# The last tiles' VectorE work on ScalarE and GpSimd, and group 0's products ahead of group 1's convolution, in a macaron block with a state-space layer

## The edit

VectorE's `h_act` of tiles 37 and 38 goes to GpSimd, which reads a copy of up that ScalarE makes; ScalarE also does the `y_copy` of tiles 35 to 38. VectorE's `setup` moves from tile 36 to tile 5, TensorE's `setup` from behind the last down product to ahead of it in layer 0, and ten dummy matmuls behind it go. The reciprocal root for group 0 of the middle layer goes from GpSimd to ScalarE, as exp(-0.5 ln v). The constant that GpSimd added to all of x at once is added a group at a time at state 6 of each group's scans. Group 0's products with W_xproj and W_dt come ahead of group 1's convolution, the silus of groups 1 to 3 and the gate product of group 1 come behind the first two scans, and all low rows are merged ahead of the high ones.

```diff
+GIVEN = 2
+GIVEN_H, GIVEN_Y = NT - GIVEN, NT - GIVEN - DOWN_AFTER
-POOL_DELTA_AT, POOL_GATE_AT = 11, 12
+POOL_CONSTANT_AT, POOL_DELTA_AT, POOL_GATE_AT = 6, 11, 12
+def given(i, start):
+    return isinstance(i, int) and i >= start
+        up_rows = scaled[:].rearrange("p s c d -> p s (c d)")
...
+                def h_act(t):                                    # GpSimd
+                    slot = t % UNROLL
+                    pool.wait_ge(up_copied, l * GIVEN + t - GIVEN_H + 1)
+                    pool.wait_ge(hact_done, 2 * (t0 + t))
+                    pool.wait_ge(down_done, t0 + t - H_SLOTS + 1)
+                    for i, half in enumerate(HALVES):
+                        pool.wait_ge(gelu_done, 2 * (t0 + t) + i + 1)
+                        pool.tensor_tensor(hact[:, slot % H_SLOTS, half], up_rows[:, (t - GIVEN_H) % 2, half],
+                                           gelu[:, slot % 2, half], ALU.mult).then_inc(hact_done, 1)
...
+                    if t - PUT_AFTER == GIVEN_Y - 1:
+                        h_act(GIVEN_H)
+                    if t - PUT_AFTER == GIVEN_Y + 1:
+                        h_act(GIVEN_H + 1)
...
-                rsqrt(1, 0)
-                pool.tensor_tensor(x[:], x[:], spread(out_c[:], 1, [P, C, D]), ALU.add).then_inc(cb_added, 1)
-                pool.wait_ge(cb_added, 1)
+                def add_constant(q):
+                    rows = x[:, bass.ds(q * GC, GC), :]
+                    pool.tensor_tensor(rows, rows, spread(out_c[:], 1, [P, GC, D]), ALU.add).then_inc(cb_added, 1)
...
+                    if n == POOL_CONSTANT_AT:
+                        add_constant(q)
...
+                def up_copy(t, slot):                            # ScalarE
+                    act.wait_ge(up_done, t0 + t + 1)
+                    nc.scalar.copy(up_rows[:, t - GIVEN_H, :], ps[:, UP_BANK[slot % 2], :]).then_inc(up_copied, 1)
+                def y_copy(t, slot):
+                    r = slot % RING
+                    act.wait_ge(down_done, t0 + t + 1)
+                    act.wait_ge(y_ready, t0 + t)
+                    act.wait_ge(scattered[r], (l * PER_SLOT[r] + t // RING) * 16)
+                    nc.scalar.copy(ysb[:, r, :], ps[:, RESULT_BANK[slot % 2], 0:D]).then_inc(y_ready, 1)
...
                     act_gelu(i, slot)
+                    if given(i, GIVEN_H):
+                        up_copy(i, slot)
+                    for lag in lags_of_step(i):
+                        if given(i, GIVEN_Y + lag):
+                            y_copy(i - lag, slot - lag)
...
+                def root(g):
+                    act.wait_ge(var_ready, GROUPS + g + 1)
+                    nc.scalar.activation(log_var[:], var_e[:, grp(g)], ACT.Ln).then_inc(act_order, 1)
+                    order[0] += 1
+                    act.wait_ge(act_order, order[0])
+                    nc.scalar.activation(rstd[:, grp(g)], log_var[:], ACT.Exp, scale=-0.5).then_inc(rstd_ready, 1)
...
+                last_copy(0)
+                root(0)
                 act.wait_ge(router_mm, 1)
                 nc.scalar.copy(turned_out[:], ps[:, SETUP_BANK[0], 0:2 * P]).then_inc(router_copied, 1)
+                load_table(ACT.Silu, 0)
+                copy_turned(1, 0)
                 act.wait_ge(router_mm, 2)
                 nc.scalar.copy(out_gate[:], ps[:, SETUP_BANK[1], 0:2 * E]).then_inc(router_copied, 1)
-                load_table(ACT.Silu, 0)
-                copy_turned(1, 0)
+                input_silu(0)
                 copy_turned(1, 1)
-                input_silu(0)
-                input_silu(1)
-                copy_turned(1, 2)
+                nc.scalar.preload_act_table_set("natural_log_exp_and_others")
...
                 decay(0, 0)
                 decay(0, 1)
                 load_table(ACT.Silu, 1)
+                input_silu(1)
                 input_silu(2)
                 input_silu(3)
...
                 tile_steps(pe, step)
+                if l == 0:
+                    setup()
                 down(NT - 1, (NT - 1) % UNROLL)
...
-                setup()
-                keep_clock(10)
                 pe.wait_ge(setup_copied, 3)
...
+                keep_clock(4)
+                turn_group(1, 0)
...
                 convolve(0)
+                through_w_z(0)
+                pe.wait_ge(router_copied, 2)
                 turn_group(1, 1)
-                through_w_z(0)
-                convolve(1)
...
-                turn_group(1, 2)
-                through_w_z(1)
                 pe.wait_ge(gate_ready, 1)
                 through_w_bc(0, ps[:, BC_BANK, :])
                 through_w_dt(0, ps[:, DT_BANK, :])
-                convolve(2)
+                convolve(1)
+                turn_group(1, 2)
                 turn_group(1, 3)
...
-                    h_act(i, slot)                               # VectorE
+                    if not given(i, GIVEN_H):
+                        h_act(i, slot)
                     for lag in lags_of_step(i):
-                        y_copy(i - lag, slot - lag, rounds(-lag))
+                        if not given(i, GIVEN_Y + lag):
+                            y_copy(i - lag, slot - lag, rounds(-lag))
                     if within(i + TURN_AHEAD):
                         up_weights(i + TURN_AHEAD, slot + TURN_AHEAD)
-                    if l == 0 and isinstance(i, int) and i == NT - TAIL:
+                    if l == 0 and isinstance(i, int) and i == HEAD - 1:
                         setup()
...
-                y_copy(NT - 1, (NT - 1) % UNROLL, (NT - 1) // RING)
...
-                add_lo(0, 0)
-                add_lo(0, 1)
+                for i in range(len(PIECES[0])):
+                    add_lo(0, i)
                 add_hi(0, 0)
                 add_hi(0, 1)
+                moved_statistics(1)
                 output_constant()
-                moved_statistics(1)
-                add_lo(0, 2)
                 normalise(1, 0)
...
                 scan(0, 0, True)
                 scan(0, 1, True)
+                gate_product(1)
+                pad_decay(1)
                 gate_product(2)
                 gate_product(3)
...
-            add_lo(1, 0)
             for i in range(len(PIECES[1])):
-                if i + 1 < len(PIECES[1]):
-                    add_lo(1, i + 1)
+                add_lo(1, i)
+            for i in range(len(PIECES[1])):
                 add_hi(1, i)
```

More of the change, by code:

```diff
@@ L110 @@
 assert GU == 2 * FC * D
+assert GIVEN < TAIL and DOWN_AFTER == 2 and HEAD > 0
 assert HEAD + LOOPS * UNROLL == NT - TAIL and UNROLL % RING == 0 and UNROLL % 6 == 0
@@ L206, in macaron_block @@
         neg_a = sb("neg_a", [P, N])
+        log_var = sb("log_var", [P, GC])
         turned_out = sb("turned_out", [P, 2 * P])
@@ L339, in macaron_block @@
         up_done, hact_done = sem("up_done"), sem("hact_done")
+        up_copied = sem("up_copied")
         down_done, y_ready = sem("down_done"), sem("y_ready")
@@ L509, in add_output @@
                 pool.wait_ge(out_scaled_s, q + 1)
+                pool.wait_ge(cb_added, q + 1)
                 pool.tensor_tensor(x[:, grp(q), :].rearrange("p c d -> p (c d)"),
@@ L590, in mamba @@
                     step(GROUPS - 1, n, False)
+                    if n == POOL_CONSTANT_AT:
+                        add_constant(GROUPS - 1)
             for g in range(0, GROUPS, 2):
@@ L691, in ffn, with last_copy @@
                 tile_steps(act, step)
+            def last_copy(l):
+                r = (NT - 1) % RING
+                act.wait_ge(down_done, (l + 1) * NT)
+                act.wait_ge(y_ready, (l + 1) * NT - 1)
+                act.wait_ge(scattered[r], ((l + 1) * PER_SLOT[r] - 1) * 16)
+                nc.scalar.copy(ysb[:, r, :], ps[:, RESULT_BANK[(NT - 1) % UNROLL % 2], 0:D]).then_inc(y_ready, 1)
             def mamba():
@@ L798, in mamba @@
                 dt_positive(0, ps[:, DT_BANK, :])
-                nc.scalar.preload_act_table_set("natural_log_exp_and_others")
                 act.wait_ge(dt_read, 1)
@@ L803, in mamba @@
                 soft_log(0)
+                copy_c(0, ps[:, BC_BANK, :])
+                copy_turned(1, 2)
                 copy_turned(1, 3)
-                copy_c(0, ps[:, BC_BANK, :])
-                act.wait_ge(decay_padded, 2)
+                act.wait_ge(decay_padded, 1)
                 act.wait_ge(sb_decay_padded, 1)
@@ L813, in mamba @@
                 nc.scalar.preload_act_table_set("natural_log_exp_and_others")
+                act.wait_ge(decay_padded, 2)
                 decay(0, 2)
@@ L854, in _ @@
             ffn(1)
+            last_copy(1)
         @block.tensor
@@ L914, in setup @@
                 pe.wait_ge(consts_ready, 1)
+                pe.wait_ge(gelu_done, 2 * NT)
+                pe.wait_ge(xT_ready, NT)
                 for k in range(TAPS):
@@ L1034, in mamba @@
                 m.then_inc(router_mm, 1)
-                keep_clock(4)
-                turn_group(1, 0)
                 convolve(0)
+                through_w_z(0)
```

(26 more changed lines are left out.)

## The computation

```python
x = x + 0.5 * ffn(layernorm(x))
x = x + mamba(layernorm(x))
x = x + 0.5 * ffn(layernorm(x))

def ffn(x):                       # 8 experts, each row goes through the best 2
    probs = softmax(x @ gate_w.T)
    topw, sel = top_k(probs, 2);  topw = topw / topw.sum()
    gate, up = split(x @ gate_up_w[e].T)          # 128 -> 2 x 512
    out = sum over the row's 2 experts of topw * ((up * gelu(gate)) @ down_w[e].T)

def mamba(x):                     # d = 128, n = 16 states, kernel of 4 taps
    x_in, z = split(x @ W_in.T)
    gate = silu(conv(x_in, W_conv) + b_conv) * z
    delta = softplus(gate @ W_dt.T + b_dt)
    B, C = split(gate @ W_xproj.T)
    h[t] = exp(delta[t] * A) * h[t-1] + delta[t] * B[t] * gate[t]     # A = -exp(A_log)
    y = sum over n of h * C + x
    return layernorm(y) * gamma + beta  @ W_out.T + b_out
```

## Baseline

| | before |
|---|---|
| median of 3 runs | 437.67 us (436.55 to 440.35) |
| profiled execution | 437.01 us, span 435.2 us |
| busy: TensorE, VectorE, GpSimd, ScalarE | 90%, 69%, 65%, 53% of the span |
| layer 0, last copy of a tile's result by VectorE | 139.76 us |
| first scan of the middle layer | 168.19 us |
| layer 1, last high rows merged | 432.6 us |

### One profiled run, no edit

One profiled execution on the slowest core, in us unless ns is written; L12 is line 12 of the kernel. 1 busy time (PEld: TensorE's weight loads), 2 busy tenths in 40 slices (PEclk: granted clock), 3 DMA queues, 4 the chain that ended last, 5 costly groups with the idle time before them and its releaser, 6 DMA issues.

```text
span 435.2 us, 10171 instructions
## 1 busy us (share of the span) xinstructions
PE 393.2 (90%) x2678; PEld 306.6 (70%) x2679; DVE 298.3 (69%) x798; ACT 231.1 (53%) x588; POOL 281.6 (65%) x264
## 2 busy tenths in 40 slices
PE   8789999999999799999989989992699999999990
PEld 5349999999999344443433435671499999999990
DVE  4875555555556978998979979889745555555547
ACT  3735444444444258985958958134564444444420
POOL 2147777787744234787787878765477777777431
PEclk9869999999999999999999999997799999999995
DMA  7953111111243005654554444001111111112235
GB/s 247 378 195 92 50 48 41 49 43 45 42 128 108 1 0 170 199 146 145 159 146 151 154 143 149 1 2 49 63 53 51 46 44 44 44 45 47 44 115 179
DMA packets 21599, 41.98 MB, mean 96 GB/s; under 512 B 4605, under 2 KB 6148, under 8 KB 21312
## 3 DMA queue, kind: packets, MB, share of 16 engines
q1 hardware_dynamic: 16576, 32.29, 22.8%
q0 software_dynamic: 4992, 9.32, 8.0%
HBM read 34.12 MB, written 8.39 MB: 98 GB/s over the span
## 4 chain that ended last, share of the span: by engine, by line
PE 63%; DVE 13%; issue 9%; POOL 8%; ACT 4%; DMA 2%; POOLq 0%; DVEq 0%; ACTq 0%
PE ps L936 32%; PE ps L961 16%; POOL shared L579 6%; PE ps L1096 4%; DVE ring_space L1529 3%; PE ps L931 2%; DVE x L1432 1%; DVE stats L1239 1%; DMA xg<-xn_rows,get_i 1%; DVE x L1443 1%; PE ps L862 1%; PE ps L1076 1%; PE ps L1069 1%; PE ps L888 1%; PE ps L1162 1%
## 5 line engine op out<-in xcount | busy, mean ns | idle before, releaser
L936 PE MATMUL ps<-xT,w_now 128*128 128x128 f32 x1248 | 152.6, 275 | 0.9 <-ACT xT L655 0.7
L936 PEld LDWEIGHTS ps<-xT,w_now 128*128 128x128 f32 x1248 | 145.8, 192 | 1.7 <-ACT xT L655 1.2
L1395 DVE TENSOR_TENSOR hidden<-ps,hidden 128x256 f32<-128x256 f32 x156 | 58.9, 419 | 87.0 <-PE ps L936 87.0
L530 POOL DMA_INDIRECT expert_rows<-ysb,put_i x78 | 84.1, 1078 | 43.5 <-DVE ysb L1403 36.4
L672 ACT ACTIVATE hidden<-ps 128x256 f32<-128x256 f32 x156 | 51.4, 381 | 110.3 <-PE ps L936 110.2
L522 POOL DMA_INDIRECT xg<-xn_rows,get_i x78 | 80.2, 1028 | 41.2 <-PE ps L931 14.0
L961 PE MATMUL ps<-w_down,hidden 128*128 x624 | 82.1, 275 | 0.0
L579 POOL TENSOR_TENSOR shared<-ring_space,w_now 128x512 f32<-128x512 f32 x48 | 62.0, 1302 | 23.5 <-DVE ring_space L1529 15.1
L961 PEld LDWEIGHTS ps<-w_down,hidden 128*128 128x128 f32 x624 | 75.7, 192 | 0.1
L1096 PE MATMUL ps<-shared,consts 128*128 128x512 f32 x128 | 66.9, 627 | 6.4 <-POOL shared L579 6.3
L665 ACT COPY w_now<-w_gate_up 128x512 f32 x78 | 48.1, 620 | 7.0 <-issue 7.0
(11 more groups left out here) (184 smaller groups left out, 426.0 us busy)
## 6 DMA issues: line engine op xcount, KB each, us to landing
w_now<-c_rows SPq DMA_DIRECT2D x48, 256.0 KB, 3.2
w_gate_up<-in_experts SPq DMA_DIRECT2D x8, 512.0 KB, 8.3
shared<-c_rows SPq DMA_DIRECT2D x16, 256.0 KB, 3.5
xn_rows<-xn SPq DMA_DIRECT2D x8, 256.0 KB, 4.1
w_down<-in_experts SPq DMA_DIRECT2D x1, 2048.0 KB, 11.4
ring_space<-expert_rows SPq DMA_DIRECT2D x2, 1024.0 KB, 5.3
xg<-xn_rows,get_i POOLq DMA_INDIRECT x78, 2.7
expert_rows<-ysb,put_i POOLq DMA_INDIRECT x78, 2.4
```

The source lines that it names most:

```text
L530: pool.indirect_dma_start(out=y_dram[l], in_=ysb[:, t % RING, :], in_offset=None, out_offset=bass.IndirectOffsetOnAxis(ap=put_i[:, t:t + 1 ...
L936: m = pe.matmul(ps[:, bank, f * P:(f + 1) * P], w_now[:, slot % W_SLOTS, first + f * P:first + (f + 1) * P], xT[:, slot % X_SLOTS, :], sta ...
L1395: dve.tensor_tensor(hact[:, slot % H_SLOTS, half], ps[:, UP_BANK[slot % 2], half], gelu[:, slot % 2, half], ALU.mult).then_inc(hact_done, 1)
```

## On the chip

New time over old: 1.0097, so slower.

The kernel is slower, by 1.0%: 441.9 us median (440.45 to 445.58, 13 runs) against 437.81 us (13 runs) of the kernel before, a ratio of 1.0097 with a 95% interval of 1.0072 to 1.0122. The profiled execution took 440.92 us with a span of 439.1 us; before it was 437.01 us and 435.2 us. So 3.9 us have to be found in the two traces.

A forecast was written before the change was run, and what follows sets the result against it. The prediction took VectorE's work, held up until tile 38's copy, to bound both layer ends: 437.7 - 7.4 - 3.1 + 1.5 + 0.8 = 429.5 us. Added handover waits made 430.0 us likeliest, 8 in 10 between 426.5 and 434.0.

The forecast's parts named there:

- 7.4 us were to come at the entry of the middle layer: Layer 0 up to the scan: third scan near 166 us instead of 173.16, a gain of 7.4 us.
- 0.8 us for table loads and VectorE's setup together: VectorE's setup at tile 5 and possible table loads around ScalarE's root: 0.8 us given back.
- The second gain: End of layer 1: high rows asked for at 422.62 us, high adds ending near 429.5 instead of 432.6, gain 3.1 us.
- VectorE is free near 133 and 417 us and does the low adds beside the last tiles: Both layers: VectorE free after tile 36; in layer 0 four low adds, 1.13 us each, run during the last tiles.
- First statistics 2.5 us earlier: Layer 0's end: high rows land near 138.5 us, so the first statistics come about 2.5 us earlier.
- The first normalised group near 143 us: Entry of the middle layer: first normalised group near 143 us instead of 145.
- First scan near 160 us, third near 166 us: Middle layer: VectorE's work of some 16.5 us puts the first scan near 160, not 168.19; late silus put the third near 166.
- 1.5 us given back to the constant in the scans: Each group's scans: the constant costs GpSimd 1.13 us but mostly fits; 1.5 us counted in all.
- The way to a slower kernel: Before the scan: low clock doubles some 12 us of TensorE's work, constant adds 4.5; about 443.5 us; over 1% slower: 0.04.

## Afterwards

### Why the prediction was wrong

The prediction was 430.0 us (426.5 to 434.0), faster. The kernel took 441.9 us against 437.8 us, slower by 1.0%.

**The step that failed.** Of the gain, 7.4 us were to come at the entry of the middle layer, with the first group normalised near 143 us and the third scan near 166. The sum went by VectorE's own work. It put the work that moved to ScalarE and GpSimd, and what stands ahead of it in their programs, at nothing but 0.8 us for table loads and VectorE's setup together. Measured, the first normalisation began at 146.69 us and the third scan at 176.02, a loss of 2.86 us. The second gain, 3.1 us at the end of layer 1 with the high rows asked for no later than before, failed in the same way: that request was held up behind a product on GpSimd.

**The main cause.** The reciprocal root of the first group, moved from GpSimd to ScalarE, finished at 146.65 us, and the first normalisation began at 146.69 us instead of 144.96 us, though its variance was known 2.65 us sooner. VectorE waited 5.36 us for it: some 2.5 us went by until ScalarE had copied the result of an empty last tile, 2.56 us in two loads of function tables, 1.28 us each, and 0.4 us in the two activations of the root. The whole entry of the middle layer hangs on that root, and TensorE, idle for 3.46 us, ran the following convolution for the most part at a granted clock of 0.50, 5.25 us instead of 3.70. TensorE's products set the third scan: it started 2.52 us after the end of the last z products in the kernel before and 2.53 us after it in the changed one, and 2.52 or 2.53 us with the table loads gone, with the clock held and with the old order of products. So it came 2.86 us late. With one line that loads the set holding both Ln and Exp beforehand, the kernel took 436.83 us, a ratio of 0.9955 to the kernel before instead of 1.0097. The Trainium skill says, in ScalarE: Activation LUTs, section Table sets: the hidden batching unit, that the set natural_log_exp_and_others has both functions, so that Ln and then Exp need one load; the traces agree: no load stood inside the root once that set was named, and two did when it was not.

**The second cause.** In layer 1 GpSimd worked on a product of empty tile 37 before it scattered tile 35, the last tile with rows. The two halves of the product took 3.73 us while VectorE's low adds ran at the same time; with those over, four such halves took 2.95 us. The high rows were asked for 5.65 us later than before. Of that, 2.15 us came from the stages ahead, 2.60 us from the late start of the scatter, and 0.90 us from a longer time between the scatter and the request, which varied between 2.3 and 3.6 us from one profiled execution to the next, the changed kernel's being 3.2. With that scatter moved ahead of the product, the changed kernel took 440.43 us, ratio 1.0045. Both repairs together gave 434.93 us, ratio 0.9921, still far from the forecast 430.0. The Trainium skill says, in SBUF — State Buffer, section Who interferes with whom, that a VectorE instruction with two SBUF inputs contends with a GpSimd instruction that reads SBUF. The traces agree for GpSimd, whose two halves went from 1.42 us to 3.73 us; VectorE's sixteen adds took 4.29 us and were not slowed. But four later adds that began while a GpSimd half ran took 1.67 us instead of 1.14, so VectorE can be the one that waits.

Point by point:

- *VectorE is free near 133 and 417 us and does the low adds beside the last tiles.* Right: 133.02 us in layer 0, and 419.35 us in layer 1, where everything was 2.15 us late by then. That its setup at tile 5 cost anything is not seen.
- *First statistics 2.5 us earlier.* Right: 2.65 us.
- *The first normalised group near 143 us.* This is the step that failed first. It began at 146.69 us. Table loads were seen as possible and priced, together with VectorE's setup, at 0.8 us in the sum; two loads of 1.28 us came, and the wait for the last tile's copy was not foreseen.
- *First scan near 160 us, third near 166 us.* Failed. The first came at 165.35 us, 2.84 us earlier than before: 18.7 us after the first normalisation, where the forecast had some 17 and the kernel before 23.2. So this stretch did shrink. But from the first scan to the third it took 10.7 us, where the forecast had 6 and the kernel before 5.0. Ahead of the third scan stand four convolutions of some 3.7 us each on TensorE, and it was busy nearly throughout, 24.3 us from the first convolution's start to the end of the last z product, and already 23.2 us in the kernel before. From 173.16 to 166 us are also 7.2 us and not 7.4, a slip without weight. Putting the old order of the products and of group 1's silu back moved the third scan by only 0.72 us and left the time at 441.91 us. The change had moved that silu alone; the silus of groups 2 and 3 stood behind ScalarE's work for the first two scans in the kernel before too. Even with the table loads gone the third scan came at 171.84 us, 1.3 us earlier than before and not 7.4. So most of the expected gain was not to be had while TensorE's work ahead of that scan stayed the same.
- *High rows asked for at best at the old time, 3.1 us gained by the merge.* The first half failed: 3.5 us were lost, beyond the lateness of the stages before. The second half was right in kind: from the request to the end of the merge took 7.85 us instead of 9.97 us, 2.1 us gained. The forecast had 6.9 us; VectorE waited 0.43 and 0.51 us between pieces of the high rows, which it had at nothing.
- *1.5 us given back to the constant in the scans.* It cost nothing visible: GpSimd was busy 0.89 us more in the scans of group 1, and the scans of all groups took 110.13 us against 110.89 us.
- *The way to a slower kernel: the clock falls, and stays low for 12 us of work.* It did fall, for about 3 us and not 12, and cost 1.55 us in one convolution. (The forecast's sum for this case, 437.7 - 10.5 + 12 + 4.5, is 443.7 and not 443.5.) The slower kernel came mostly another way, by the late root and the late scatter. With twelve more dummy matmuls in TensorE's gap the clock stayed at 1.00 and the kernel took 439.45 us, ratio 1.0028.

What stays open: the gains by the ratios of the runs (about 6 us without the table loads, 3 us with the clock held) are larger than those read from the traces at the third scan (4.18 and 1.69 us). By the medians alone they are 5.1 and 2.5 us. The time from tile 35's scatter to the request that it releases took between 2.3 and 3.6 us in the seven profiled executions, and covers about 1 us of the second. For the first, the executions of the changed kernel differ: five of thirteen took 443.5 to 445.6 us at a mean granted clock of 0.950 to 0.956, while the profiled one took 440.92 us at 0.961; without the table loads all ten took 436.3 to 438.6 us at 0.961 to 0.965. And in the one profile at 0.950, that of the kernel with the old order put back, the convolution took 6.60 us instead of 5.25. A longer stretch at the lower clock in some executions would fit this; it is not shown, as none of those five was traced. Nor was it tried what the copy of the empty tile ahead of the root costs.

### What to carry to other kernels

When work is moved to an engine, read what stands ahead of it in that engine's program, and not only its own duration: here a root of two activations of 0.2 us each arrived 5.5 us after its input, because of two table loads and the copy of an empty tile. Find what the next stage's start waits for, and keep work for empty or unneeded tiles behind it in every queue; a scatter that releases a load goes ahead of a product of an empty tile. Before an earlier first step is booked as a gain, add up the work of the engine that sets the step after next.

### What the runs showed of the hardware

- A GpSimd product of 128x256 with both inputs in SBUF took 0.7 us by itself (two in 1.42 us) and 1.9 us (two in 3.73 us) beside VectorE instructions that read two SBUF inputs back to back; those were not slowed (sixteen in 4.29 us). Four such VectorE instructions that began while a GpSimd product ran took 1.67 us instead of 1.14.
- After 3.46 us of idle TensorE the granted clock went to 0.50 about a microsecond into the next work and was back at 1.00 by 153 us; in the kernel with the old order, after the same 3.46 us, it was back by 155 us, and the convolution took 6.60 us. With 0.76 and 0.87 us of idle time in the same place it stayed at 1.00.
- An Exp, then a Ln and an Exp, with only copies and a multiplication between them, got three table loads of 1.28 us without a set named ahead of them, and one with it.
- From the start of tile 35's scatter to the request that it releases took 2.3 to 3.6 us, for the same transfer in seven executions of different kernels.
